# A pre-norm transformer layer on eight cores: where in the order of work a slot ends

### What does this kernel compute?

```
xn  = layernorm(x)                                  # per token, 1024 features
per head of xn:
    q = [rms_norm(q_c), rms_norm(q_c) @ W_QR.T]     # q_c: two low-rank products
    k = [rms_norm(k_c), xh @ W_KR.T]                # k_c, v: two low-rank products
    attn = softmax(q @ k.T / 8 + causal)            # exact row maximum
    out  = (attn @ v) @ W_O.T
x   = x + out
y   = x + gelu(layernorm(x) @ w1 + b1) @ w2 + b2    # hidden size 4096
```

### What does the change do?

In the generator, a slot's entry is held back until behind a step that took the second-layer turn (the two steps around the burst and the ends of the order excepted). For VectorE, the split of the pair's maxima into two bf16 parts moves from behind the first maximum of the next pair to right behind `row_max`, at the slot's entry.

```diff
@@ schedule()
     stores = []
+    done = []
@@
             if len(late) > 2 or (late and nk == 0):
                 while len(late) > 1 or (late and nk == 0):
                     yield ("context",) + late.pop(0)
+                second = False
             else:
+                second = True
                 more = 1 if combine and q < 64 else 0
@@
             while stores and stores[0][1] == 0:
                 yield ("store",) + stores.pop(0)[0]
+            if second:
+
+                for g in done:
+                    yield "slot", g, 0
+                done = []
         for e in combine:
             yield e
-        yield "slot", gs, 0
+        done.append(gs)
+        if second or s == BURST or nk == 0 or ns == 0:
+            for g in done:
+                yield "slot", g, 0
+            done = []
         if s == BURST:
@@ dve_program()
                         axis=AX.X, op=ALU.max).then_inc(dv_s, 1)
-                    if qt == 0 and k == 0 and n >= 1:
-                        split_max(n - 1)
                     if summed is not None:
                         divide(summed)
                         summed = None
@@
                     if 0 <= a < NSLOT and a % 4 == 3:
                         row_max(a // 4)
-                    if a == NSLOT:
-                        split_max(NP - 1)
+                        split_max(a // 4)
                     if a == -4:
                         split_bias()
```

### What did one profiled run look like?

One profiled execution on the slowest core, in us unless ns is written; L12 is line 12 of the kernel. 1 busy time (PEld: TensorE's weight loads), 2 busy tenths in 40 slices (PEclk: granted clock), 3 DMA queues, 4 the chain that ended last, 5 costly groups with the idle time before them and its releaser, 6 DMA issues.

```text
span 4492.9 us, 85645 instructions; the slowest of 8 cores (4466.6 to 4492.9 us)
## 1 busy us (share of the span) xinstructions
PE 3793.0 (84%) x30679; PEld 1942.5 (43%) x30679; DVE 1944.6 (43%) x2466; ACT 2012.7 (45%) x2950; POOL 1131.4 (25%) x750
## 2 busy tenths in 40 slices
PE   3467898899778988899888899899978999989978
PEld 1223444444444443444435454444434544444446
DVE  3352535634334463653324264463433446364410
ACT  2334454454334545455443444555434454544421
POOL 4342222211323231121124232221232323102010
PEclk6578999999899999999989999999989999999989
DMA  5679985655677675456467677555466776644344
GB/s 113 119 154 197 198 185 145 150 167 128 162 180 183 184 163 162 136 144 168 116 178 196 184 175 156 151 159 154 129 155 186 197 185 160 170 125 128 126 117 150
DMA packets 701279, 711.40 MB, mean 158 GB/s; under 512 B 495844, under 2 KB 610564, under 8 KB 668104
## 3 DMA queue, kind: packets, MB, share of 16 engines
q1 hardware_dynamic: 609480, 504.55, 44.4%
q0 software_dynamic: 54528, 117.46, 11.2%
q10 hardware_dynamic: 36864, 83.90, 6.9%
HBM read 504.45 MB, written 117.44 MB: 138 GB/s over the span
## 4 chain that ended last, share of the span: by engine, by line
PE 63%; DVE 9%; DMA 8%; ACT 8%; issue 7%; SPq 3%; POOL 2%; ACTq 1%; DVEq 0%; POOLq 0%
PE ps_f L961 15%; PE ps_t L934 10%; PE ps_f L934 10%; PE ps_s L813 7%; PE ps_t L840 6%; DVE mcol L1108 6%; PE ps_pv L874 4%; PE ps_t L844 4%; ACT p_t L1210 4%; PE ps_l L879 3%; DMA mrow<-mst 2%; DMA xl<-x2s 2%; PE ps_s L898 1%; DMA x2T<-x2h 1%; DMA k_s<-kst 1%
## 5 line engine op out<-in xcount | busy, mean ns | idle before, releaser
L1108 DVE TENSOR_REDUCE mcol<-ps_s 128x2 f32<-128x1024 f32 (+3 forms) x1280 | 1362.6, 1065 | 1187.8 <-PE ps_s L813 710.9
L1210 ACT ACTIVATE p_t<-ps_t 128x1024 bf16<-128x1024 f32 (+3 forms) x1280 | 1148.3, 897 | 1578.8 <-PE ps_t L844 828.5
L961 PE MATMUL ps_f<-wst,hT 128*128 128x256 bf16 x8192 | 1041.9, 278 | 0.0
L961 PEld LDWEIGHTS ps_f<-wst,hT 128*128 128x128 bf16 x8192 | 759.9, 99 | 282.8 <-issue 163.3
L813 PE MATMUL ps_s<-k_sb,qT 64*128 64x512 bf16 (+3 forms) x2560 | 473.3, 362 | 252.3 <-DVE mcol L1108 219.4
L840 PE MATMUL ps_t<-mrow,aux_w 64*128 64x512 bf16 (+3 forms) x2560 | 473.0, 357 | 197.2 <-DMA mrow<-mst 104.7
L934 PE MATMUL ps_f<-x2T,wst 128*128 128x512 bf16 x2048 | 482.5, 390 | 62.6 <-DMA x2T<-x2h 53.6
L1145 DVE TENSOR_REDUCE ms<-sq 128x16 f32<-128x1024 bf16 x120 | 146.5, 1221 | 861.8 <-ACT vtok L1228 861.8
L844 PE MATMUL ps_t<-qT,k_sb 64*128 64x512 bf16 (+3 forms) x2560 | 475.4, 355 | 1.5 <-issue 1.5
L934 PE MATMUL ps_t<-x2T,wst 128*128 128x512 bf16 x2048 | 463.9, 379 | 13.2 <-ACT hT L1298 13.2
L874 PE MATMUL ps_pv<-p_t,v_sb 128*64 128x512 bf16 (+3 forms) x2560 | 470.6, 369 | 0.0
(11 more groups left out here) (128 smaller groups left out, 2889.6 us busy)
## 6 DMA issues: line engine op xcount, KB each, us to landing
wst<-w_s SPq DMA_DIRECT2D x240, 1024.0 KB, 6.1
xp<-x POOLq DMA_DIRECT2D x128, 256.0 KB, 5.4
x2s<-xp POOLq DMA_DIRECT2D x128, 256.0 KB, 3.5
xl<-x2s SPq DMA_DIRECT2D x64, 512.0 KB, 4.9
xr<-x2s SPq DMA_DIRECT2D x64, 512.0 KB, 8.0
y<-xr SPq DMA_DIRECT2D x64, 512.0 KB, 4.9
xln<-x POOLq DMA_DIRECT2D x62, 512.0 KB, 5.8
v_s<-vtok SPq DMA_DIRECT2D x64, 256.0 KB, 2.9
```

The lines of the kernel that those rows point to most:

```text
L961: i = t.matmul(ps_f[:, tc * 256:(tc + 1) * 256], hT[:, kc * 512 + tc * 128:kc * 512 + (tc + 1) * 128], wst[c % RING][:, kc % 16 * 256:(kc ...
L1108: v.tensor_reduce(out=mcol[n % 2][:].rearrange("p (s c) -> p s c", c=4)[:, 2 * qt:2 * qt + 2, k], in_=ps_s[:].rearrange("p (h c) -> p h c" ...
L1210: a.activation(out=p_t[tb_n % 4][:].rearrange("p (h q) -> p h q", q=512)[:, :, q0:512], in_=ps_t[:].rearrange("p (h q) -> p h q", q=512)[: ...
```

### How fast was the old version?

| | |
|---|---|
| median of 3 runs | 4495.45 us (4491.6 to 4498.07) |
| profiled execution, time | 4494.76 us |
| its span, slowest core (core 3) | 4492.9 us; cores 4466.6 to 4492.9 us |
| granted TensorE clock, mean of each core | 0.943 to 0.947 |
| TensorE matmuls busy | 3793.0 us (84%) |
| VectorE busy | 1944.6 us (43%), 2466 instructions |
| ScalarE busy | 2012.7 us (45%) |
| GpSimd busy | 1131.4 us (25%) |
| chain that ended last | PE 63%, DVE 9%, DMA 8%, ACT 8%, issue 7% |

### Did it help?

Change in run time: +0.93%.

The kernel with the change takes 4541.76 us (median of 4 runs, 4536.9 to 4544.48), the kernel before 4496.76 us (4491.6 to 4500.9). The ratio is 1.0093, with a 95% interval of 1.0065 to 1.0121: slower by about 42 us. The profiled execution took 4543.17 us; its cores' spans are 4510.4 to 4541.3 us (before: 4466.6 to 4492.9 us) at granted clocks of 0.940 to 0.946.

A forecast was written before the change was run, and what follows sets the result against it. TensorE was taken to bound the kernel (matmuls 63% of the span's chain of waits, VectorE 9%); some 10 us gained against some 2 us at three or four block ends summed to about 8 us less, 4487 us, between 4464 and 4508 us.

The forecast's parts named there:

- The moved split costs about as much as before: On VectorE, at all 128 pairs: the split of the maxima at its new place was priced about the same as before.
- The earlier split gives mrow little: Transposed maxima, in the one-step-slot stretch: little gain from the earlier split, as SyncE stays held by its earlier transposes.
- The division behind the maximum, some 10 us less: One-step slots that ended behind contexts: maximum before division saves TensorE four times 2 to 3 us, 20 us at most.
- ScalarE's and SyncE's work a step later, some 2 us at the end of three or four blocks: Deferred slots: ScalarE's and SyncE's work comes a step later, costing some 2 us at the end of three or four blocks.
- The way to slower that the forecast named: One-step pairs: SyncE's transposition of maxima, deferred behind a weight-load step, comes late, 1.5 us in some 20 pairs; 4520 us.
- In slots of three steps ... nothing: Slots of three steps: the statistics only move from one step's slack to the other's, so no gain or loss.

### Why was the prediction wrong?

The forecast was 4487 us, about 8 us faster, with a range of 4464 to 4508 us; measured were 4541.76 us, 0.93% slower. The step that failed is the price of the moved split, taken as unchanged; the deferral's price was mis-sized besides. The main cause: the change puts work in front of what TensorE waits for, in two queues that are served in order. On VectorE the split of the maxima stands between one pair's last maximum and the next pair's first (TensorE's waits for maxima went from 214.0 to 259.7 us in a core); on SyncE the 1 MB weight load stands before the transposition of the maxima. With the split's move alone the kernel was 0.29% slower [0.13, 0.44], with the deferral of the slots' entries alone 0.56% [0.32, 0.81]; the two add up to 0.85% of the 0.93% [0.65, 1.21].

**"The moved split costs about as much as before": wrong, and the step that failed.** In the trace a step of scores, key block and contexts was 1.94 us of TensorE's time, and the way from scores by the maximum (1.23 us) to the next scores 1.79 us. Before, the split ran behind the maximum, in time that VectorE had; moved, it made the start of the maximum 0.36 us later and TensorE waited 0.48 us in the pair that was looked at. Over a core this was 61.6 us more waiting at the second unit of scores of a pair (18.8 to 80.4 us; a unit is the scores of one slot against one group of 512 keys, and blocks with one key group are left out). A copy of the split into an unused tile at the new place, with the real split left where it was, cost 0.88% [0.54, 1.21], so holding VectorE there is enough to lose time. The forecast had two rows that point to this, the maximum's 1.22 us and TensorE's wait of 0.77 us for it, and read them for the division only.

**"The earlier split gives mrow little": right for mrow, but it left out x2T.** With only the split moved, TensorE waited 15.1 us less for the transposed maxima (mrow) and 10.5 us less for the transposed tiles of the feed-forward network (x2T). But with the idle copy of the split, which lets no transfer go earlier, the waits for mrow fell by 11.5 us too, and those for x2T by 2.2 us, as TensorE came later. What can be put down to SyncE being let past its wait for the split earlier is at most about the difference, 3.6 us for mrow and 8.3 us for x2T. Together with 10.0 us less of waits for maxima, as the copy is added work and the moved split is not, this is 21.9 us, about the distance between the 0.29% of the moved split and the 0.88% of the copy.

**The division behind the maximum, some 10 us less: right in kind and size as a wait, but no time.** Waits for maxima fell by 13.7 us with the deferral alone and by 15.0 us with VectorE's deferral alone, and in the kernel with the whole change VectorE stood 40.0 instead of 154.7 us for ScalarE's reciprocal (one core). The kernel with VectorE's deferral alone was 0.12% slower [-0.04, 0.29]: TensorE then waited 6.1 us more for mrow and 7.7 us more for the exponentials. Which of these waits replaces which was not taken apart.

**ScalarE's and SyncE's work a step later, some 2 us at the end of three or four blocks: mis-sized.** SyncE's alone was 0.31% [0.08, 0.53], some 14 us. The way to slower that the forecast named was this mechanism, a transposition held behind the weight load's step. It struck not in 20 pairs by 1.5 us, but in one pair of each of three blocks with one key group. There the 1 MB load went ahead of the transposition of the maxima, which landed 9.5 instead of 6.6 us behind its issue, and TensorE waited 18.1 instead of 9.3 us for the three of them. A second transposition in each of these blocks landed 4.0 us later, and nothing waited for it. The waits for the tiles of the next keys (xkT) rose by 8.1 us, but those for mrow just before them fell by as much or more, and the time of that stretch stayed. The three blocks lost 6.2 us of the 16 us by which the spans grew, averaged over the cores; the rest is not explained. ScalarE's and GpSimd's part showed no loss of its own that could be measured.

**"In slots of three steps ... nothing": wrong, and most so by the two halves together.** The four blocks with three key groups took 20.4 us longer, averaged over the cores of one profiled execution, against 10.5 us with the deferral alone and 4.1 us less with the split alone. The waits at the second unit of a pair were 5.2 us there before and with the deferral alone, 19.8 us with the split alone and 34.7 us with both. At the start of the pairs at slots 20 and 24 the first half of the split was caught by GpSimd's work (a cast of 1.69 instead of 0.18 us in block 10), where the deferral had moved the one onto the other. Over a core the casts of over 0.4 us went from 17 to 37, and the time of all 128 casts from 34.9 to 53.0 us; with the split alone they were 24 and 43.8 us.

**What stays open.** Of the deferral's 0.56% SyncE's part is shown, at 0.31%. The rest is within the intervals of SyncE's (0.31%) and VectorE's (0.12%) parts added, but of the 16.5 us more of waits for mrow VectorE's part alone gives 6.1 us and SyncE's 0.6 us, and the chain that makes the rest was not followed. Waits do not add up to time one for one: with the split alone they rose by 24 us in a core and the span by 12 us, both averaged over the cores. A kernel with the deferral for VectorE only and the split in front of the maximum was not tried.

### What carries over to other kernels?

Where one buffer goes back and forth between two engines, ask of every short operation not how long it takes, but whether it stands before or behind the operation that frees the buffer: moved from behind it to before it, the two short operations cost some 13 us here in 128 places, and a copy of them added before it some 40 us. Take as slack only what the timeline shows between the end of that operation and the wait for it, in the shortest step and not in the mean one. When a queue's entries are put off, list what now goes ahead of them in each in-order engine: a 1 MB load that passed a small, urgent transfer made it land 3 to 4 us later here.

### What did the runs show of the hardware?

A short VectorE operation can last as long as GpSimd's. In the kernel after, core 3, at the start of a pair in block 10 (VectorE and GpSimd, with TensorE's wait):

```profile
2758.60 0.80 POOL L485 DMA_DIRECT2D xp<-x  x1
...
2758.96 1.69 DVE L1097 CAST mst<-m 128x8 bf16<-128x8 f32 x1 [0.17 <-DVE m L1088]
2759.43 1.17 POOL L494 TENSOR_TENSOR xp<-xp,cxT 128x512 f32<-128x512 f32 x1
2760.76 0.20 DVE L1099 TENSOR_TENSOR mst<-m,mst 128x8 bf16<-128x8 f32 x1
2760.93 1.23 DVE L1120 TENSOR_REDUCE mcol<-ps_s 128x2 f32<-128x1024 f32 x1
...
2762.30 0.39 PE L825 MATMUL ps_s<-k_sb,qT 64*128 64x512 bf16 x2 [1.85 <-DVE mcol L1120]
```

The cast of eight numbers in each partition began while GpSimd was issuing a DMA and ended at 2760.65, 0.05 us behind GpSimd's addition (2760.60); TensorE waited 1.85 us. Behind the division shown above, the same befell the subtraction, 1.77 us to 2366.77, with GpSimd's multiplication ending at 2366.72. Every cast or subtraction of the split that lasted over 0.4 us had a GpSimd operation or DMA issue beside it, in the kernels before and after; the maxima, with their source in PSUM, kept their 1.23 us throughout, and `row_max`, with its source in SBUF, never lasted over 0.19 us. The Trainium skill ("SBUF — State Buffer", Who interferes with whom) says that VectorE and GpSimd share a pair of SBUF ports, that casts and operations with two SBUF inputs can need it, that tensor_reduce on trn2 does not, and that whoever comes second waits for the other's whole instruction; the trace agrees by the ends of the long casts, 0.05 us behind GpSimd's, and by `row_max`, and shows a wait across two GpSimd instructions on end. But not every operation beside GpSimd's waited: in the kernel before, 29 of 43 casts and all 34 subtractions that began well inside GpSimd's 3.78 us scaling of x2h lasted under 0.4 us.

A short dependent operation costs more than its time: between row_max and the cast, and between a maximum and row_max, VectorE stood 0.17 us each. The two operations of the split, 0.26 and 0.20 us busy, held the next maximum from 800.73 to 801.45, 0.72 us.
